# Layer 0's first norm: scaled and shifted after the transpose, its row form on GpSimd

**Profiler page.** One profiled execution on the slowest core, in us unless ns is written; L12 is line 12 of the kernel. 1 busy time (PEld: TensorE's weight loads), 2 busy tenths in 40 slices (PEclk: granted clock), 3 DMA queues, 4 the chain that ended last, 5 costly groups with the idle time before them and its releaser, 6 DMA issues.

```text
span 949.7 us, 14619 instructions
## 1 busy us (share of the span) xinstructions
PE 816.6 (86%) x4856; PEld 488.1 (51%) x4856; DVE 584.7 (62%) x1677; ACT 493.9 (52%) x881; POOL 424.8 (45%) x437
## 2 busy tenths in 40 slices
PE   5769889899866789998998988998999898789977
PEld 2345546557532334576645444676646363434545
DVE  6597865775748935668747855766746753635121
ACT  1268886766701356577732456677733426055521
POOL 4579787855202437398302536497401122013220
PEclk8789999999985988999998999999999998887989
DMA  7777986445570036367651047366521126100000
GB/s 237 175 224 250 268 264 178 150 123 146 163 137 2 1 68 156 116 197 224 173 146 45 2 114 173 126 209 202 130 48 46 45 68 150 29 1 2 1 23 22
DMA packets 80046, 114.75 MB, mean 121 GB/s; under 512 B 7691, under 2 KB 43359, under 8 KB 79971
## 3 DMA queue, kind: packets, MB, share of 16 engines
q1 hardware_dynamic: 79971, 113.81, 43.2%
HBM read 86.33 MB, written 2.10 MB: 93 GB/s over the span
## 4 chain that ended last, share of the span: by engine, by line
PE 60%; DVE 17%; issue 7%; ACT 6%; DMA 4%; POOL 3%; SPq 2%; DVEq 0%; ACTq 0%
PE psD L924 11%; PE psD L936 11%; PE psE L958 7%; PE psC L971 5%; PE psS L950 4%; PE psC L1016 4%; PE psD L896 4%; DMA qk<-work 3%; PE psD L912 3%; DVE tiles L1374 3%; POOL tiles L561 2%; PE psS L986 2%; PE psE L1004 2%; PE psD L903 2%; DVE junk L1389 2%
## 5 line engine op out<-in xcount | busy, mean ns | idle before, releaser
L561 POOL TENSOR_TENSOR tiles<-tiles,mask_neg 128x512 f32<-128x512 f32 x256 | 300.3, 1203 | 62.3 <-DMA tiles<-in_fside_Bx16xSxS 47.2
L1374 DVE CUSTOM_DVE_ANT_0 tiles<-psS,tiles 128x512 f32<-128x512 f32 x256 | 173.7, 687 | 131.8 <-PE psS L950 115.0
L696 ACT ACTIVATE prob<-psE 128x512 f32<-128x512 f32 x256 | 151.5, 598 | 88.8 <-PE psE L958 81.6
L687 ACT ACTIVATE tiles<-tiles,rmax 128x512 f32<-128x512 f32 x224 | 162.3, 726 | 48.2 <-DVE rmax L1374 47.5
L958 PE MATMUL psE<-ident,tiles 128*128 128x128 f32 x1024 | 159.1, 278 | 10.9 <-ACT prob L696 10.5
L958 PEld LDWEIGHTS psE<-ident,tiles 128*128 128x128 f32 x1024 | 125.7, 143 | 61.8 <-ACT prob L696 29.5
L936 PE MATMUL psD<-w,work 128*128 128x256 f32 x512 | 132.9, 386 | 3.4 <-ACT hT L739 2.4
L924 PE MATMUL psD<-hT,w 128*128 128x512 f32 x256 | 127.3, 618 | 9.3 <-DVE work L1340 5.9
L602 POOL TENSOR_SCALAR_AFFINE_SELECT prob<-prob 128x256 f32<-128x256 f32 x128 | 50.1, 415 | 185.4 <-ACT prob L708 185.4
L1389 DVE CUSTOM_DVE_ANT_0 junk<-psS,later 128x128 bf16<-128x128 f32 x192 | 82.2, 443 | 76.2 <-PE psS L986 75.5
L950 PE MATMUL psS<-qk 96*128 96x512 bf16 x256 | 100.5, 395 | 22.7 <-DVE rmax L1374 15.4
(11 more groups left out here) (120 smaller groups left out, 1017.6 us busy)
## 6 DMA issues: line engine op xcount, KB each, us to landing
tiles<-in_fside_Bx16xSxS SPq DMA_DIRECT2D x256, 256.0 KB, 3.0
qk<-work SPq DMA_DIRECT2D x96, 256.0 KB, 5.8
w<-in_L_cond_W SPq DMA_DIRECT2D x12, 1024.0 KB, 5.4
res<-in_x SPq DMA_DIRECT2D x4, 512.0 KB, 5.8
out<-x SPq DMA_DIRECT2D x3, 512.0 KB, 2.8
mask_u<-in_mask_Bx1xSxS_bk SPq DMA_DIRECT2D x4, 256.0 KB, 6.5
qk<-mT SPq DMA_DIRECT2D x64, 3.0 KB
prob<-in_L_cond_W_ada SPq DMA_DIRECT2D x1, 512.0 KB
```

Of the source, the lines that this page charges most:

```text
L561: pool.tensor_tensor(tile(b, s), tile(b, s), mask_neg[:, tile_of(s)[1], :], ALU.add).then_inc(masked, 1)
L687: act.activation(tile(b, s), tile(b, s), ACT.Identity, scale=-1.0, bias=rmax[0][:, s:s + 1]).then_inc(shifted_a, 1)
L696: act.activation(prob0[:, part_no % 2, j, :, s % 2 * P:(s % 2 + 1) * P], psE[:, e_no(0, b, s) % 2, :].rearrange("p (k q) -> p k q", k=T), ...
L1374: dve.tensor_tensor_reduce(tile(b, s), psS[:, n % 2, :], tile(b, s), 1.0, -3e38, ALU.add, ALU.max, rmax[0][:, s:s + 1]).then_inc(s_drained, 1)
```

**Old kernel.**

| what | value |
|---|---|
| median of 3 runs | 956.56 us (955.17 to 959.86) |
| the profiled execution | 951.38 us, of it a span of 949.7 us |
| PE, DVE, ACT, POOL busy, share of the span | 86%, 62%, 52%, 45% |
| mean granted TensorE clock | 0.935 |

**Task.**

```python
emb = silu(sin_emb(timestep)) @ W_ada + b_ada      # one row of 512 per sequence
scale, shift = split(emb, 2)
x = ln(src) * (1.0 + scale) + shift                # per channel
q, k, v = x @ Wq + bq, x @ Wk + bk, x @ Wv + bv
probs = softmax(where(mask, -inf, q @ k.T / 4 + attention_bias))
x = x + (probs @ v) @ Wo + bo                      # the modulated x is also the residual
h = ln(x) * g2 + beta2
x = x + gelu2(h @ W1 + b1) @ W2 + b2
```

**Patch.**

1. Layer 0's first norm takes the way of the other twelve. DVE runs `normalise` into `xh` in place of `modulate`, PE transposes `xh`, ACT applies scale and shift as it copies. The per-partition scale and shift come from `ada_col`: in the opening PE transposes `ada4` (4 rows by 512) in four small transposes and DVE copies the result, once for all four sequences.
2. The row form moves to GpSimd. The new `modulate` there multiplies `xh` with the scale row into `res[b]` (128x1024), adds the output bias to the shift row (128x256), and adds that row to `res[b]` (128x1024); it replaces `add_bo`, which was one instruction of 128x1024. It comes at slot `t1 + 2`, as `add_bo` did, in Y(0) and Y(1); at step 58 in X(-1) (before: 16); and for sequence 0 between the first six masks and the seventh (before: step 8 of X(-1)).
3. As `xh` now serves all norms, each `normalise` waits for the transposes of the norm before it, and after a first norm of layer 0 for GpSimd's reading of `xh`. `keep_ada` waits for GpSimd's last addition for the sequence before.
4. In the opening: `inv_std` goes ahead of two memsets on GpSimd, `turn_mask` behind the norm on DVE, `ada_rows` behind the query and key projections on PE, `keep_ada` behind the copies of their results on ACT; GpSimd's masks no longer wait for the norm.
5. In Y(0) and Y(1) SP issues the first half's `to_roles` ahead of the last `max_rows`.
6. Slots move: `ln` 3 to 6 in X(-1); `ln`, `ada`, `t2`, `x1`, `masks` in Y(0) (19 to 20, 14 to 17, 29 to 27, 53 to 56, 41 to 44); `ln` 20 to 21 and the first `v` 68 to 67 in Y(1); a few slots of `turn`, `out`, `t2`, `f1`, `f2`, `per`, `late`, `x1`, `v` in the other phases. The rule for when DVE normalises changes too: in Y(0) at slots 29 and 31 (before 23 and 25), in Y(1) at 34 and 36 (before 24 and 26), in X(-1) at steps 10 and 12 (before 7 and 9).

```diff
+    ("X", -1): Plan(pre=(0, 1), ln=6, ada=5, t1=14, qk=16, qk_by=4),
+    ("Y", 0): Plan(tail=(0, 1), turn=2, out=(9, 10), ln2=13, t2=27, x1=56, masks=44, pre=(0, 2), ln=20, ada=17, t1=31, qk=33, qk_by=4, v=(46, 48)),
+    ("Y", 1): Plan(tail=(0, 2), turn=4, out=(9, 12), ln2=15, t2=32, ffn=(1, 0), ..., x1=66, masks=44, pre=(0, 3), ln=21, ada=16, t1=44, qk=49, qk_by=5, v=(67, 71)),
...
 # SP, in_y
+                if at.pre and not at.pre[0]:
+                    to_roles(*at.pre, 0)
                 max_rows(b, 3)
...
 # GpSimd
-            def add_bo(b):
-                pool.wait_ge(rows_in, N_ROWS)
-                wait_bank(pool, 0, b, "T1", C - 1)
-                add_row(res[b], res[b], bo_all[0], bo_added)
+            def modulate(b):
+                pool.wait_ge(norm_ready, T * (NORMS.index((0, b, 0)) + 1))
+                wait_emptied(pool, 0, b, "ada", 0)
+                pool.tensor_tensor(res[b][:, :, :], xh[:, :, :], ada[:, 0:D].unsqueeze(1).to_broadcast([P, T, D]), ALU.mult).then_inc(rows_scaled, 1)
+                pool.wait_ge(rows_in, N_ROWS)
+                pool.tensor_tensor(ada[:, D:2 * D], ada[:, D:2 * D], bo_all[0][:, :], ALU.add).then_inc(shift_set, 1)
+                pool.wait_ge(rows_scaled, b + 1)
+                pool.wait_ge(shift_set, b + 1)
+                add_row(res[b], res[b], ada[:, D:2 * D], bo_added)
...
-                    yield at.t1 + 2
-                    add_bo(b)
+                    yield at.t1 + 2 if at.tail else STEPS - MASK_AHEAD
+                    modulate(b)
...
+            inv_std(0, 0, 0)
             for t in (vx[0], vx[1]):
                 pool.memset(t[:, :, :], 1.0).then_inc(ones_set, 1)
-            inv_std(0, 0, 0)
-            pool.wait_ge(norm_ready, T)
             for s in range(MASK_AHEAD):
                 add_mask(0, s)
-            def first_bo():
-                yield 8
-                add_bo(0)
+            modulate(0)
 # ACT
-                        scale, shift = 1.0, 0.0
+                        scale, shift = (ada_col[:, x * C + c, b:b + 1] for x in range(2))
...
-                    act.wait_ge(norm_ready, T * (NORMS.index((0, b - 1, 0)) + 1))
+                    act.wait_ge(bo_added, b)
...
-            keep_ada(0)
+            act.wait_ge(ada_col_ready, 1)
             keep_turned(0, 0, "T1")
             for i in range(2 * C):
                 keep_high(0, 0, i)
+            keep_ada(0)
 # PE
-            ada_rows(0)
+            for i in range(2 * C):
+                mm = pe.transpose(psS[:, 1, i * B:(i + 1) * B], ada4[:, i * P:(i + 1) * P], ident[0:B, 0:B])
+            mm.then_inc(ada_turned, 1)
             transposed(0, 0, "T1")
...
                 project_qk(0, 0, i)
+            ada_rows(0)
 # DVE
-            turn_mask(0, mask_known)
+            dve.wait_ge(ada_turned, 1)
+            dve.tensor_copy(ada_col[:, :, :].rearrange("p i b -> p (i b)"), psS[:, 1, 0:2 * C * B]).then_inc(ada_col_ready, 1)
...
             def normalise(l, b, which, src, half):
                 n = NORMS.index((l, b, which))
+                if n and half == 0:
+                    pl, pb, second = NORMS[n - 1]
+                    wait_bank(dve, pl, pb, "T2" if second else "T1", C - 1)
+                    if not pl and not second:
+                        dve.wait_ge(rows_scaled, pb + 1)
...
-                        yield max(at.ln + 4, at.ada + 2) + 2 * half
-                        modulate(b, half)
+                        yield max(at.ln + 4, at.t2 + 2 if at.tail else 0) + 2 * half
+                        normalise(0, b, 0, res[b], half)
...
             for half in range(2):
-                modulate(0, half)
+                normalise(0, 0, 0, res[0], half)
+            turn_mask(0, mask_known)
```

More of the change, by code:

```diff
@@ L83 @@
 PLANS = {
[L84 to L87, removed]
@@ L91 @@
-    ("Y", 2): Plan(tail=(0, 3), turn=5, out=(9, 12), ln2=15, t2=28, ffn=(1, 1), f1=(1, 3, 5, 7, 10, 13, 15, 17), step=1, f2=(20, 31), per=2.25, early=(0, 3), g1=(38, 40, 41, 43, 44, 46, 49, 49), g_step=0, g2=(52, 59), g_per=2.0, x1=65, pre=(1, 3), ln=67, t1=67, qk=72, qk_by=2),
-    ("Y", 3): Plan(tail=(1, 2), turn=9, out=(7, 7), late=(1, 3, (3, 5)), ln2=12, t2=20, ffn=(1, 2), f1=(21, 23, 24, 25, 26, 27, 27, 32), step=1, f2=(58, 82), per=0.8, x1=62),
-    ("end", 3): Plan(tail=(1, 3), turn=1, out=(11, 11), ln2=13, t2=20, ffn=(1, 3), f1=(23, 24, 25, 27, 28, 29, 30, 32), step=1, f2=(39, 48), per=2.0),
+    ("start", 0): Plan(pre=(0, 0), ln=0, ada=11, t1=2, qk=4, qk_by=2, v=(12, 14)),
@@ new lines @@
+    ("X", -1): Plan(pre=(0, 1), ln=6, ada=5, t1=14, qk=16, qk_by=4),
+    ("X", 0): Plan(tail=(0, 0), turn=5, out=(9, 10), late=(0, 1, (3, 4)), ln2=13, t2=18, ffn=(0, 0), f1=(21, 22, 24, 25, 27, 28, 31, 31), step=0, f2=(34, 43), per=3.0, pre=(1, 0), ln=50, t1=57, qk=58, qk_by=2, v=(65, 67)),
+    ("Y", 0): Plan(tail=(0, 1), turn=2, out=(9, 10), ln2=13, t2=27, x1=56, masks=44, pre=(0, 2), ln=20, ada=17, t1=31, qk=33, qk_by=4, v=(46, 48)),
+    ("X", 1): Plan(tail=(1, 0), turn=2, out=(9, 13), ln2=17, t2=27, ffn=(0, 1), f1=(1, 3, 5, 7, 10, 13, 15, 17), step=0, f2=(17, 29), per=2, pre=(1, 1), ln=40, t1=49, qk=50, qk_by=2, v=(59, 60)),
@@ L94 @@
+    ("Y", 3): Plan(tail=(1, 2), turn=9, out=(7, 8), late=(1, 3, (3, 6)), ln2=12, t2=20, ffn=(1, 2), f1=(21, 23, 24, 25, 25, 27, 29, 33), step=1, f2=(57, 83), per=0.8, x1=66),
+    ("end", 3): Plan(tail=(1, 3), turn=0, out=(11, 11), ln2=13, t2=19, ffn=(1, 3), f1=(31, 33, 34, 37, 38, 38, 38, 41), step=1, f2=(42, 48), per=2.0),
 }
@@ L516, in in_y @@
                 if at.pre:
-                    for c in range(C):
-                        to_roles(*at.pre, c)
+                    if at.pre[0]:
+                        to_roles(*at.pre, 0)
+                    to_roles(*at.pre, 1)
             for kind, b in PHASES:
@@ L1285, in normalise @@
                         .then_inc(norm_ready, 1)
-            def modulate(b, half):
-                wait_emptied(dve, 0, b, "ada", 0)
-                dve.wait_ge(rstd_ready, NORMS.index((0, b, 0)) + 1)
-                for t in (2 * half, 2 * half + 1):
-                    last = mark(dve.scalar_tensor_tensor(out=res[b][:, t, :], in0=res[b][:, t, :], scalar=mv[:, t, 0:1],
-                                                         in1=ada[:, 0:D], op0=ALU.subtract, op1=ALU.mult))
-                dve.wait_ge(v_step, last)
-                for t in (2 * half, 2 * half + 1):
-                    dve.scalar_tensor_tensor(out=res[b][:, t, :], in0=res[b][:, t, :], scalar=rstd[:, t:t + 1],
-                                             in1=ada[:, D:2 * D], op0=ALU.mult, op1=ALU.add).then_inc(norm_ready, 1)
             def norm(l, b, which, src, at):
```

21 lines of the change are left out of this document (11 added, 10 removed).

**Outcome.** New time over old: 0.9897, so faster.

The changed kernel takes 946.28 us (median of 4 runs, 943.09 to 947.59) against 955.87 us for the kernel before (4 runs, 952.57 to 959.86). The ratio is 0.9897, with a 95% interval of 0.9874 to 0.992: some 9.6 us faster. The forecast was 948, with a range of 939 to 957.

A forecast was written before the change was run, and what follows sets the result against it. No single engine bounds the whole; time is lost where one stands still, as PE does during DVE's norm in X(-1). Terms -3.8 - 4.7 + 1.5 - 0.3 - 1.1 - 0.3 = -8.7 took 956.6 to 948 us, range 939 to 957.

The forecast's parts named there:

- Opening, -3.8 forecast: Opening: first projection 3.0 us sooner, and another 0.8 from a split running beside an idle POOL.
- low bound of -4.3: Opening: the largest gain allowed for; the other bound was -2.4 us.
- X(-1), -4.7 forecast: X(-1): DVE's norm falls from 9.7 to 5.0 us, on the path since PE starves there; bounds 0 and -8.1.
- the long end: X(-1): four normalising instructions at 1.25 us each beside a full POOL, 5.0 us, from a range of 1.6 to 5.0.
- Hand-over, +1.5 forecast: End of X(-1): `modulate`, 5.3 us, overruns POOL's 4.58 us gap by 0.7 and may hold DVE's mask; bounds 0 and +5.3.
- Over 7 us was the sign that this step was wrong: Hand-over: first masks of X(0) over 7 us behind the last of X(-1), 4.6 in the kernel before.
- Y(0), -0.3 forecast: Y(0): DVE saves 1.9 us, less 0.8 for transposes, 0.4 for POOL's holds, 0.4 for queued copies; bounds -1.9 and +4.
- Y(1) and X(2)'s entry, -1.1 and -0.3 forecast: Y(1): DVE saves 2.4 us, a late triangle costs 1.3; X(2)'s entry: 0.3 of PE's 1.31 us wait for copies goes.
- +1.3 for the triangle: Y(1): `modulate` ends at 538.0 instead of 536.1, the triangle comes about 2 us later and the product waits, +1.3 us.
- Rival 1: GpSimd's long instructions hold DVE up at the end of X(-1), in Y(0) and Y(1): slower, 964 us; chance 0.13.
- Rival 2: Only the opening gains; PE paces X(-1), Y(0) and Y(1) give back their savings: 954 us, chance 0.22.
- Rival 3: PE's clock holds once fed; Y(0)'s stretch alone gives back up to 5.4 us: 943 us, chance 0.10.

The follow-up runs named there:

- memset_first: Changed kernel with GpSimd's two memsets of ones ahead of the turning of the weights' columns; 944.64 us, ratio 0.989.
- old_2_3: Changed kernel with the old form of layer 0's first norm for sequences 2 and 3, at the changed slots; 947.75 us, ratio 0.992.
- opening_only: New form for sequence 0 alone, opening as changed; sequences 1 to 3, slots and copies' order as in the kernel before; 954.0 us, ratio 0.9974.
- pool_adds: Kernel before with only GpSimd's two additions of X(-1) moved, behind the first six masks and to X(-1)'s end; 956.53 us, ratio 1.0006.
- mod_mid: Changed kernel with GpSimd's scaling of sequence 1 at step 16, in the middle of X(-1); 946.75 us, ratio 0.9898.
- mod_late: Changed kernel with GpSimd's scaling of sequence 1 moved from ahead of that sequence's first six masks to behind them; 944.71 us, ratio 0.9882.
- mult_twice: Changed kernel with GpSimd's multiplication done twice with the same result at each of the four places; 953.36 us, ratio 0.9973.
- roles_back: Changed kernel with all twelve copies of Y(0) and Y(1) behind the last maxima's again; 946.34 us, ratio 0.9913.

**Why the prediction was right, and where it was off.**

**The result** lies 1.7 us under the forecast, and the sum of -8.7 compares with -9.0 of PE's idle time and -9.6 of the medians. Several terms were off in opposite directions, so that the sum comes this close is in part luck.

**Opening, -3.8 forecast, -2.7 found.** The chain came much as worked out: transposes at 0.41 us in memset_first, where I had 0.5; norm 1.38 for 1.6; 1.89 from its end to the projection for 1.51; the wait for the copies still there (3.48 against 4.30). What failed is an edit that I left without a price: `inv_std` ahead of the memsets puts a memset beside DVE's small instruction on the norm's chain. It costs 1.5 us in the row and, in one pair, 1.9 at the first score. Without it the opening is 39.1 to 40.0 us long against 44.2, that is 4.2 to 5.1 shorter, around my low bound of -4.3.

**X(-1), -4.7 forecast, -6.9 found up to the last mask.** The mechanism was right: PE's wait of 5.18 us for DVE is gone, and old_2_3 against opening_only shows the stage shorter. The size was off for two reasons. I took the long end for the four normalising instructions, 5.0 us; they took 3.18, so DVE saved 6.5 us. And I put GpSimd's relief at nothing. With the old norm that holds nearly (pool_adds: the last mask 1.0 us sooner), but not with the new one: with the scaling back in the middle, mod_mid has its last mask only 3.4 us sooner than the kernel before. The 6.9 belong to both moves together.

**Hand-over, +1.5 forecast, +2.7 found.** Over 7 us was the sign that this step was wrong, and it was 7.3; against the other gaps without GpSimd's work (4.25 to 5.84) the price is 1.5 to 3.1, the forecast its low end. I had counted the 0.7 us by which `modulate` overruns the gap, and one held instruction; found were 5.8 us of GpSimd, then 1.55 us of waiting for the mask. That the scaling costs here, mod_late and mult_twice show from both sides; how much, they leave open.

**Y(0), -0.3 forecast, -1.0 in PE's idle time.** The blocked maxima were there (4.3 us for four) and cost PE nothing: doubled multiplication left Y(0) as long as it was. The bounds hold; the runs cannot resolve a term of this size.

**Y(1) and X(2)'s entry, -1.1 and -0.3 forecast, -0.1 found together.** DVE's saving is there and is used up: PE's waits of 1.48 and 0.76 us behind the old norm are gone, but 1.48 behind the held maxima are new, and a wait behind DVE's reduction of the next mask (2.27 us, now close behind the norm) grows from 0.46 to 1.29. That price of `modulate` was not in my sum for Y(1). The one that was, +1.3 for the triangle, does not appear, since it is just in time; mult_twice shows that the mechanism is real. At X(2)'s entry the wait fell by 0.25, as forecast. What I had wrong is what the copies' order is worth: I priced it against the 1.31 us of before, but with the old order PE waits 4.63 in the changed kernel (roles_back), since it comes 1.3 us sooner in the stage and the copies land 2.0 us later.

**Rival 1** (GpSimd holds DVE up) is real as a mechanism and not as a sum: the holds are in the opening, at the hand-over, in Y(0) and in Y(1), and PE pays for all but Y(0)'s. The rule that I had cited from the Trainium skill (SBUF — State Buffer, section "SBUF: two separate sides"), that whoever starts first keeps the shared pair for its whole instruction, agrees with these rows: in Y(0) DVE's last piece ends at 299.28, POOL's addition at 299.25. **Rival 2** falls with X(-1)'s length. **Rival 3** did not happen where it had its price: Y(0)'s clock went from 0.78 to 0.76. In X(-1), where PE is fed, the clock rose from 0.94 to 0.97, but PE's busy time fell by only 0.3 us.
